# Adjacency rows packed by TensorE beside the first stage, and plain neighbour sums moved into the attention passes

### What is the reference?

```python
def gnn(x, adj, W_w, W_b, a):                       # x is the layer-normed input
    h = (x @ W_w.T + W_b).reshape(Bn, 8, 32)
    s_src = jnp.einsum('bhd,d->bh', h, a_src)
    s_dst = jnp.einsum('bhd,d->bh', h, a_dst)
    e = leaky_relu(s_src[:, None, :] + s_dst[None, :, :], negative_slope=0.2)
    e = jnp.where(adj[:, :, None] == 0, -1e9, e)
    attn = softmax(e, axis=1)
    return elu(jnp.einsum('ijh,jhd->ihd', attn, h).reshape(Bn, 256))
x = x + gnn(layernorm(x), adj, W_w, W_b, a)         # adj: 3327 x 3327 int32
x = x + ffn(layernorm(x), ...)                      # untouched by the change
```

### Which lines change?

The adjacency stage is gone. In `project`, GpSimd issues the loads of all 26 slabs into four buffers in place of two. VectorE turns each slab to zeros and ones, TensorE multiplies each 128x128 block by a 128x64 matrix that transposes it and packs two rows into one number, and ScalarE copies the result as 16-bit integers (two adjacency bytes) to the adjacency tile. Nine slabs go between the 26 row tiles of the first stage (`ALONG`), 17 beside and behind the weighted features of the heads. GpSimd's products of that part go to VectorE. In `attention` TensorE multiplies each adjacency tile itself with the 66 feature columns, into PSUM buffers of their own (`full`), 338 matmuls more in a pass. VectorE adds the high and low parts in one more step of the combination. The passes of TensorE and the tiles of the first stage are written out, not looped. The remaining lines of the diff rename buffers or give them other room.

```diff
-COMBINE = (1, 2, 3, 4)
+COMBINE = (1, 2, 3, 4, 5)
+FILLS = 4
...
+        stage = keep.stage
+        NS = len(stage)
+        pack = sb("p_pack", [P, P // 2], BF16)
+        packs = xh[0][:, 0:P // 2]
+        cuts = [T * n // FILLS for n in range(FILLS + 1)]
+        ps_a = [pb(f"p_psa{k}", [P, 512]) for k in range(2)]
...
+                pairs = ident[:].rearrange("p (n k) -> p k n", k=2)
+                v.tensor_scalar(packs, pairs[:, 0], 64.0, None, ALU.mult).then_inc(pk_done, 1)
+                dve.wait_ge(pk_done, 1)
+                v.scalar_tensor_tensor(pack[:], pairs[:, 1], 16384.0, packs, ALU.mult, ALU.add).then_inc(pk_done, 1)
...
+                def edges(t):
+                    dve.wait_ge(in_adj[t % NS], 16 * (t // NS + 1))
+                    v.tensor_scalar(stage[t % NS][:, 0:N], stage[t % NS][:, 0:N], 0.0, None, ALU.not_equal).then_inc(edge, 1)
...
+                for t in range(T):
+                    lows(t, t % 2)
+                    if t + 2 < T:
+                        normal(t + 2, t % 2)
+                    if t in ALONG:
+                        edges(ALONG.index(t))
...
                     v.tensor_tensor(prod[h % 2][0], haug[:, :, h, :], bc(bexp[:, :, h], HA), ALU.mult).then_inc(prod_b, 1)
+                    v.tensor_tensor(prod[h % 2][1], haug[:, :, h, :], bc(dexp[:, :, h], HA), ALU.mult).then_inc(prod_d, 1)
...
                         v.tensor_tensor(o[:, :, HA:2 * HA], prod[h % 2][n], o[:, :, 0:HA], ALU.subtract).then_inc(xb_low, 1)
+                        if len(ALONG) + 2 * h + n < T:
+                            edges(len(ALONG) + 2 * h + n)
+                for t in range(len(ALONG) + 2 * H, T):
+                    edges(t)
...
-                pool.wait_ge(scaled, 2)
-                for h in range(H):
-                    if h >= 2:
-                        pool.wait_ge(xb_low, 2 * (h - 1))
-                    g.tensor_tensor(prod[h % 2][1], haug[:, :, h, :], bc(dexp[:, :, h], HA), ALU.mult).then_inc(prod_d, 1)
...
+                for s in range(NS):
+                    g.memset(stage[s][:, N:NP], 0.0).then_inc(pad_done, 1)
+                pool.wait_ge(pad_done, NS)
+                for n in range(PARTS - 1):
+                    pool.wait_ge(in_x[n], 16)
+                for t in range(T):
+                    rows = LAST if t == T - 1 else P
+                    if t >= NS:
+                        pool.wait_ge(filled, FILLS * (t - NS + 1))
+                    g.dma_start(stage[t % NS][0:rows, 0:N], adj[t * P:t * P + rows, :]).then_inc(in_adj[t % NS], 16)
...
+                def place(t):
+                    for m in range(FILLS):
+                        n = FILLS * t + m
+                        act.wait_ge(filled, n + 1)
+                        s_.activation(keep.col16(cuts[m], cuts[m + 1], t),
+                                      ps_a[n % 2][:, 0:(cuts[m + 1] - cuts[m]) * (P // 2)].rearrange("p (j i) -> p j i", i=P // 2),
+                                      ACT.Copy).then_inc(placed, 1)
...
+                for t in range(T):
+                    if t + 1 < T:
+                        highs(t + 1, (t + 1) % 2)
+                    outs(t, t % 2)
+                    if t in ALONG:
+                        place(ALONG.index(t))
...
                         s_.activation(part(h, n)[:, :, 0:HA], prod[h % 2][n], ACT.Copy).then_inc(xb_high, 1)
+                        if 2 * h + n and len(ALONG) + 2 * h + n - 1 < T:
+                            place(len(ALONG) + 2 * h + n - 1)
+                for t in range(len(ALONG) + 2 * H - 1, T):
+                    place(t)
...
+                def fill(t):
+                    pe.wait_ge(edge, t + 1)
+                    for m in range(FILLS):
+                        n = FILLS * t + m
+                        if n >= 2:
+                            pe.wait_ge(placed, n - 1)
+                        for j in range(cuts[m], cuts[m + 1]):
+                            last = t_.matmul(ps_a[n % 2][:, (j - cuts[m]) * (P // 2):(j - cuts[m] + 1) * (P // 2)],
+                                             stage[t % NS][:, j * P:(j + 1) * P], pack[:], start=True, stop=True)
+                        last.then_inc(filled, 1)
+                pe.wait_ge(pk_done, 2)
...
+                for t in range(T):
+                    if t + 1 < T:
+                        transposes(t + 1, (t + 1) % 2)
+                    products(t, t % 2)
+                    if t in ALONG:
+                        fill(ALONG.index(t))
...
+                for t in range(len(ALONG), len(ALONG) + 4):
+                    fill(t)
...
-def adjacency(nc, adj, identity, keep):
...
+                for t in range(len(ALONG) + 4, T):
+                    fill(t)
...
         acc = [pb(f"g_acc{s}", [P, NB, 512]) for s in range(2)]
+        full = [pb(f"g_full{s}", [P, NB, 512]) for s in range(2)]
...
-                            v.tensor_tensor(comb[1][:, lo:hi], at[:, lo:hi], sums(b, hi - lo)[:, 1], ALU.subtract).then_inc(evac, 1)
+                            v.tensor_reduce(comb[1][:, lo:hi], full[s][:, b, 0:(hi - lo) * XA].rearrange("p (t k a) -> p t a k", k=2, a=HA),
+                                            AX.X, ALU.add).then_inc(step, 1)
                     elif part == 2:
+                        hold(dve, step, 6 * p + 4)
+                        for b, lo, hi in banks:
+                            v.tensor_tensor(comb[1][:, lo:hi], comb[1][:, lo:hi], sums(b, hi - lo)[:, 1], ALU.subtract).then_inc(evac, 1)
...
-                with pe.Fori(0, PASSES // 2) as r:
-                    for n in range(2 * NU):
-                        s, j = n // NU, n % NU
+                for p in range(PASSES):
+                    half, s = p // H, p % 2
+                    for j in range(NU):
+                        n = s * NU + j
                         if j == 0:
-                            pe.wait_ge(loaded[s], 48 * (r + 1))
-                            pe.wait_ge(evac, 2 * (2 * r + s) + 2)
-                        hold(pe, ready, 2 * NU * r + n + 1)
+                            pe.wait_ge(loaded[s], 48 * (p // 2 + 1))
+                            pe.wait_ge(evac, 2 * p + 2)
+                        for c in range(UNIT):
+                            col = UNIT * j + c
+                            for it in range(HT):
+                                b, at = it // PER, it % PER
+                                t_.matmul(full[s][:, b, at * XA:(at + 1) * XA], keep.adj8(col, half * HT + it), xo[s][:, 1, col, :],
+                                          start=(col == 0 and at == 0), stop=col == T - 1, skip_group_check=True)
+                        hold(pe, ready, NU * p + j + 1)
                         for c in range(UNIT):
                             col = UNIT * j + c
                             for it in range(HT):
@@ -700,7 +640,7 @@
     fall = sb("r_fall", [P, B, H, HA])
...
+                keep.adj8 = lambda j, i: adjT[:, j, :].bitcast(FP8)[:, i * P:(i + 1) * P]
+                project(nc, x, adj, w, wb, a, identity, scratch_u, scratch_x, keep)
```

More of the change, by code:

```diff
@@ L36 @@
 CREDIT = 16
-COMBINE = (1, 2, 3, 4)
+COMBINE = (1, 2, 3, 4, 5)
+FILLS = 4
+ALONG = (1, 4, 7, 10, 13, 16, 19, 22, 25)
 def chain(eng, sem, per=0, turn=0):
@@ L113, in project @@
         tv = sb("p_tv", [P, T, H])
-        t1 = sb("p_t1", [P, T, H])
+        t1 = keep.a[:].rearrange("p h t -> p t h")
         bexp = sb("p_bexp", [P, T, H])
@@ L120, in project @@
                 for s in range(2)]
-        xb = [sb(f"p_xb{s}", [P, T, 2 * HA], FP16) for s in range(2)]
+        xb = [room[:, 0:T * 2 * HA].rearrange("p (t a) -> p t a", t=T) for room in keep.spare]
         def part(h, n):
-            return keep.xd[:, h] if n else xb[h % 2][:]
-        ps_w = [pb(f"p_psw{k}", [P, 512]) for k in range(KC)]
+            return xb[2 * n + h % 2]
+        stage = keep.stage
[4 more added lines that the diff above has]
+        ps_a = [pb(f"p_psa{k}", [P, 512]) for k in range(2)]
         ps_t = [pb(f"p_pst{k}", [P, 512]) for k in range(2)]
         ps_h = [pb(f"p_psh{k}", [P, 512]) for k in range(2)]
+        ps_w, ps_u = ps_h, ps_t
+        in_adj = [sem(f"p_inadj{n}") for n in range(NS)]
+        pk_done, edge, filled, placed = sem("p_pack_done"), sem("p_edge"), sem("p_filled"), sem("p_placed")
         ps_b = pb("p_psb", [P, 512])
         ps_s = pb("p_pss", [P, 512])
-        z_done, in_w, in_b, in_x = sem("p_zeroed"), sem("p_in_w"), sem("p_in_b"), [sem(f"p_inx{n}") for n in range(PARTS)]
+        z_done, in_w, in_b, in_id, in_x = sem("p_zeroed"), sem("p_in_w"), sem("p_in_b"), sem("p_in_id"), [sem(f"p_inx{n}") for n in range(PARTS)]
         wt_done, waug_done, st_done = sem("p_wt"), sem("p_waug"), sem("p_stats")
@@ L183, in _ @@
                     dve.wait_ge(in_x[n], 32 if n == PARTS - 1 else 16)
-                    with dve.Fori(cut[n], cut[n + 1]) as t:
-                        v.bn_stats(st[:, bass.ds(t, 1), :].rearrange("p a c -> p (a c)"),
```

(131 more changed lines are left out.)

28 lines of the change are left out of this document (11 added, 17 removed).

### Where does the old version spend its time?

One profiled execution on the slowest core, in us unless ns is written; L12 is line 12 of the kernel. 1 busy time (PEld: TensorE's weight loads), 2 busy tenths in 40 slices (PEclk: granted clock), 3 DMA queues, 4 the chain that ended last, 5 costly groups with the idle time before them and its releaser, 6 DMA issues.

```text
span 1833.1 us, 56022 instructions
## 1 busy us (share of the span) xinstructions
PE 1319.8 (72%) x20515; PEld 1078.3 (59%) x20515; DVE 1492.4 (81%) x6211; ACT 863.0 (47%) x1311; POOL 462.6 (25%) x834
## 2 busy tenths in 40 slices
PE   3849999678888778911687668669678669668635
PEld 2537777578887778910344447447457546546534
DVE  5764444489888889868589999999999999999973
ACT  1510000599998999813434254344344335335112
POOL 0222222000000000070025344345335335335330
PEclk9969999889888889965566787777778778779567
DMA  4146565122121222041000000000000000000000
GB/s 119 58 138 106 98 108 97 78 80 75 47 80 47 76 80 80 4 127 57 31 1 1 2 12 12 1 12 12 7 6 12 12 1 12 12 1 12 12 1 18
DMA packets 36455, 79.96 MB, mean 44 GB/s; under 512 B 7530, under 2 KB 26653, under 8 KB 36124
## 3 DMA queue, kind: packets, MB, share of 16 engines
q1 hardware_dynamic: 27688, 53.34, 8.3%
q0 software_dynamic: 3744, 22.14, 6.9%
q10 hardware_dynamic: 4820, 1.85, 0.4%
HBM read 85.29 MB, written 13.95 MB: 54 GB/s over the span
## 4 chain that ended last, share of the span: by engine, by line
DVE 25%; PE 11%; POOL 6%; issue 5%; ACT 3%; DVEq 0%; POOLq 0%; DMA 0%; ACTq 0%
DVE f_oa L1523 5%; PE f_psb L1296 3%; DVE f_idx L1467 3%; DVE f_zr L1456 2%; DVE f_idx L1462 2%; PE f_pss L1205 2%; DVE f_top L1460 2%; PE f_psb L1286 2%; DVE f_top L1452 2%; POOL f_ecand L1617 2%; POOL f_cand L1617 2%; DVE f_wob L1520 2%; DVE f_ob L1521 2%; DVE f_ob L1519 1%; ACT f_qT L1345 1%
## 5 line engine op out<-in xcount | busy, mean ns | idle before, releaser
L591 ACT ACTIVATE g_amask<-yT,g_nv 128x1664 fp8e4<-128x1664 f32 x256 | 403.7, 1669 | 37.6 <-PE g_acc L683 27.3
L683 PE MATMUL g_acc<-xd,g_amask 128*128 128x66 f16 x6656 | 240.9, 200 | 86.4 <-DVE g_amask L646 36.1
L683 PEld LDWEIGHTS g_acc<-xd,g_amask 128*128 128x128 fp8e4 x6656 | 230.3, 101 | 91.5 <-issue 91.5
L1286 PE MATMUL f_psb<-f_wob,f_oa 92*128 92x32 f16 x1664 | 92.5, 188 | 187.9 <-DVE f_oa L1523 177.0
L1286 PEld LDWEIGHTS f_psb<-f_wob,f_oa 92*128 92x128 f16 x1664 | 90.0, 104 | 191.7 <-DVE f_oa L1523 179.7
L629 DVE TENSOR_SCALAR xd<-yT,g_nv 128x1664 fp8e4<-128x1664 f32 x160 | 166.2, 1081 | 37.6 <-PE g_acc L683 37.6
L469 DVE TENSOR_SCALAR a_col<-a_pst 128x1024 uint8<-128x1024 bf16 x104 | 99.2, 1017 | 108.2 <-PE a_pst L498 108.2
L505 PE MATMUL a_psd<-xd,a_col 128*128 128x264 f16 x1352 | 159.2, 276 | 0.0
L646 DVE SCALAR_TENSOR_TENSOR g_amask<-g_amask,adjT 128x832 uint32<-128x832 uint32 x128 | 130.6, 1020 | 27.6 <-ACT g_amask L591 25.8
L683 PE MATMUL g_acc<-xd 128*128 128x66 f16 x4160 | 143.5, 195 | 0.0
L505 PEld LDWEIGHTS a_psd<-xd,a_col 128*128 128x128 fp8e4 x1352 | 127.9, 95 | 25.4
(11 more groups left out here) (254 smaller groups left out, 3091.0 us busy)
## 6 DMA issues: line engine op xcount, KB each, us to landing
yT<-in_adj POOLq DMA_DIRECT2D x25, 831.8 KB, 7.2
xd<-scratch_x SPq DMA_DIRECT2D x16, 858.0 KB, 5.9
yT<-scratch_u SPq DMA_DIRECT2D x16, 832.0 KB, 4.5
scratch_x<-p_xb SPq DMA_DIRECT2D x8, 429.0 KB, 2.5
scratch_x<-xd SPq DMA_DIRECT2D x8, 429.0 KB, 2.6
f_x<-scratch_x SPq DMA_DIRECT2D x26, 128.0 KB, 2.4
out<-f_x SPq DMA_DIRECT2D x25, 128.0 KB, 1.7
p_xs<-in_x SPq DMA_DIRECT2D x3, 768.0 KB, 8.3
```

The lines of the kernel that those rows point to most:

```text
L591: ins = s_.activation(buf[n][:, c, :], ub[s], ACT.Sign, bias=nv[s][:, UNIT * j + c:UNIT * j + c + 1], scale=-1.0, saturate=False)
L683: last = t_.matmul(acc[s][:, b, at * XA:(at + 1) * XA], buf[n][:, c, it * P:(it + 1) * P], xo[s][:, :, col, part * HA:(part + 1) * HA], st ...
L1286: last = t_.matmul(bank[:].rearrange("p (b m g) -> p b m g", b=EB, g=QUAD)[:, :, m, :], oa[:, at // QUAD].rearrange("p a g -> p (a g)"), w ...
```

### How long did it take before?

| what | value |
|---|---|
| median of 3 runs | 1840.61 us |
| the profiled execution's own time | 1834.8 us |
| its span | 1833.1 us |
| first stage, from the start to about | 112 us |
| adjacency stage, last ScalarE copy at | 331.8 us |
| attention stage, first loads issued at | 335.5 us |
| attention's first and last mask matmul start | 347.2 and 779.9 us |
| busy over the span: TensorE, VectorE, ScalarE, GpSimd | 72%, 81%, 47%, 25% |

### What happened to the run time?

The kernel now needs 2.6% less time.

The changed kernel took 1792.34 us (median of 4 runs, 1779.81 to 1795.93), the kernel before 1838.75 us beside it. The ratio is 0.9739, 95% interval 0.9696 to 0.9783, so the change takes 46 us off. The profiled execution of the changed kernel took 1779.8 us, the fastest of its runs, with a span of 1778.0 us.

The account below looks back on a forecast made before the run. The prediction took ScalarE's masks to bound attention before the change and TensorE's matmuls after it. From 1841 us it took 145 us saved before attention and added 71 us in attention: 1767 us, forecast as 1765 us, range 1735 to 1805 us.

Parts of the forecast that it names:

- The first stage would end near 190 us, set by the loads and VectorE together: First stage, now with slab loads and conversions: ends near 190 us, bound by loads and VectorE.
- 145 were forecast: Time before attention: the adjacency stage, 223 us from 112 to 335 us, goes; first stage ends near 190, saving 145 us.
- the estimated 1 to 2.2 us: First stage, VectorE: 26 slab conversions at 1 to 2.2 us each.
- Attention would take 518 us, bound by TensorE at 31.3 ns a matmul: Attention: 1014 matmuls a pass make 31.7 us, 16 passes 508 us, with about 10 us of start 518 us.
- Attention runs at ScalarE's pace: Attention before the change: 16 masks of 1669 ns make 26.7 us a pass, 427 us in 16; TensorE waits for masks.
- The stretch that the prediction read: TensorE, busy throughout: 828 matmuls in 27 us, 32.6 ns each, at a granted clock of 0.99.
- a risk for the supply of instructions: Attention: TensorE's stream slows by clock or instruction supply to 41 ns a matmul, 675 us, total 1924 us; slower result 8%.
- The 427 us: Attention before the change: 16 passes at ScalarE's 26.7 us each.
- The stages behind attention would stay as they were: Stages after attention: given no term in the sum, so no change in time.
- the sum behind it: Whole kernel: 1841 - 145 + 71 = 1767 us.

### Why was the prediction right, and where its steps missed?

**The main cause.** The larger part of the gain comes from writing out TensorE's attention passes, 33 to 36 us of it. Moving the packing and the sums is worth the rest, and is itself a large saving in front less a large cost in attention: in the profiled pair the change takes 157 us from the time before attention and gives 89 us back in attention, and 12.5 us in the stages behind.

For the time before attention: with 50 of the 52 product matmuls of each slab left out of the old adjacency stage, attention began 55 us earlier (292.0 rather than 347.3 us). The other 101 us, down to 190.6 us, are left for the packing beside the first stage, the four load buffers, the single conversion of a slab and the written-out first stage together; these were not tested one by one. For attention: with 312 of the 338 plain-sum matmuls of a pass left out, attention took 411.2 us rather than 521.7 us, so the moved sums cost about 110 us there. In the old stage they had cost 55 us; moved, they cost twice that. (With them left out of the old stage the kernel fell by 85 us, since its looped attention also took 24 us less; no experiment isolates that part.)

Writing out TensorE's passes is what pays for it: in the kernel before, that edit alone gave 1807.6 us against 1840.3 us, 32.7 us less, and with the passes looped again the changed kernel took 1823.0 us, only 16 us under the kernel before. So the packing with the moved sums is worth 16 us without the writing out of the passes and 21 us (1807.6 to 1786.6 us) on top of it.

**The first stage would end near 190 us, set by the loads and VectorE together: right in time and for the loads, not for VectorE.** Its last adjacency copy starts at 182.7 us and attention's loads are issued at 183.5 us (335.5 us before), so 152 us went where 145 were forecast. The DMA engines are full late in the stage (share 1.02 from 150 to 180 us), while VectorE is busy for 13.8 of these 30 us. The conversions took 1026 ns a slab, the low end of the estimated 1 to 2.2 us. What was not foreseen is that the new loads also hold up x: nothing computes from 20 to 30 us while the DMA share is 1.04, and with the loads issued behind all of x the kernel took 1772.5 us rather than 1786.6 us.

**Attention would take 518 us, bound by TensorE at 31.3 ns a matmul: right in kind, small by 11 us.** From its first load (183.5 us) to its last matmul's start (712.3 us) it took 529 us. The rate held, 30.8 ns in a full stretch at a granted clock of 1.00, which makes 500 us of its 16,224 matmuls. Of the other 29 us, 7 us pass before the first matmul, for its loads, and behind it TensorE stands idle for 15 us of "issue" and 3 us for a mask.

**"Attention runs at ScalarE's pace": the step that failed.** The prediction multiplied 1669 ns by 16 to 26.7 us a pass and took 427 us for the bound of the kernel before. The same 256 masks run in 401 us wherever nothing stops them. The kernel before was 29 us above that, since at each of the seven jumps back of TensorE's loop the stream stopped twice, for 3.2 to 3.8 us and 2.5 to 5.0 us, and ran at half clock in between: in the window from 447 to 467 us it issued 304 matmuls at a mean clock of 0.74, with the passes written out 571 at 1.00. The stretch that the prediction read, 828 matmuls in 27 us from 411 to 438 us, lay between two of these turns. The prediction gave the writing out no gain at all; it named it only as a risk for the supply of instructions. It was the other way round: the loop was what starved TensorE. The stops at the jumps back fall together with the data loads of a later pass (DMA share 0.70 from 452.6 to 456.4 us); with the changed kernel's passes looped, a stop within a turn, at a DMA share of 0.03, was shorter (2.4 us against 3.8 to 4.1 us at the jumps). Whether the data loads lengthen the stops at the jumps was not tested.

That the total still came out in the range is in part luck. The 427 us were in no term of the sum: it took the old attention as measured, 447 us from the loads on, with the stops in it, and the new one at the rate of a stretch without stops. Only the written-out passes have such a stream. With the passes looped attention took 567.5 us and the kernel 1823.0 us, outside the range.

The Trainium skill, page "Advanced Engine Details and Errata", section "ISA Cache", gives TensorE 128 KB for instructions, in lines of 16 KB or 256 instructions. By that page of the Trainium skill a turn of the old loop, 1352 matmuls with as many weight loads, is an estimated 169 KB and can't stay in it. The runs agree: the stop comes at the turn (3.76 us of "issue" at 268.5 us in the changed kernel with its passes looped) and goes with the loop, and the instruction queue moved 119 packets with the old loop and 102 with the passes written out, so the body was not kept from turn to turn. The Trainium skill, page "TensorE: Matmul & The Clock Gate", section "HAM oscillation — how this bites in real kernels", describes the second half: an engine that idles between its bursts of matmuls comes back at half clock each time. The trace agrees: the first 26 matmuls behind the stop still took 0.94 us, as before it, but the next 52 took 2.88 us where 52 had taken 1.77 us.

**The stages behind attention would stay as they were: wrong by 12.5 us.** They take 1063.6 to 1068.4 us in every variant of the changed kernel and 1051.6 to 1053.5 us in every variant of the old one, though their code is the same. Moving VectorE's program by 89 instructions removed the one idle time that only the changed kernel had (12.6 us), and 1068.4 us still remained. Most of it, 10.6 of the 12.5 us, lies in the expert loop: from its first to its last `f_oa` instruction of VectorE it took 778.9 us before and 789.5 us in the changed kernel. What makes it longer stays open.

The forecast was 27 us low (1765 us against 1792 us) and the sum behind it, 1767 us, 25 us. In the profiled pair, 7 us of greater saving in front stand against 13 us more in attention (84 rather than 71, from first load to last matmul) and 12.5 us behind, which makes 19 us. The remaining 6 us come from single executions: the profiled one of the changed kernel took 12.5 us less than the median, that of before 4 us less, and the 1841 us that the sum began with were 2 us above the later median of 1838.75 us.

### What carries over to other kernels?

Work moved from a stage of its own into a stage with idle time is free only up to that idle time. Here TensorE had some 4 us a pass to spare (676 matmuls in 20.8 us, where ScalarE's masks take 25.1 us) and got 10 us more, so count the new bound and compare it with what the stage really needed. The pace of an engine is the distance between its starts, not the mean duration of one instruction. Where a loop body of TensorE is thousands of instructions long, look at the windows around its turns: a low granted clock with "issue" idle there is time that writing the loop out can give back. New loads that are issued early can also delay the load that all else waits for.

### What was not expected of the hardware?

- A jump back in a loop of 2028 matmuls stops TensorE for 3.8 to 4.1 us, and a stretch at half clock can follow: 36 us in the whole kernel, with six such jumps.
- The loop's body is loaded anew in every turn: 119 packets of instructions in the kernel before, 102 with the same passes written out.
- The same looped attention took 432.6 us in one kernel and 408.3 us in another whose TensorE program ahead of it was shorter. In the first the two stops of a turn lie 4.4 to 6.8 us apart, in the second 19.2 to 20.6 us. It was only seen, not tested by a run of its own.
- An idle time of VectorE of 1.4 us in each of nine turns (12.6 us) appeared in an untouched loop, went when 89 instructions were put far ahead of it, and came back as a wait elsewhere.
